# A pipelined decoder layer: one group of batch rows per loop turn in place of two

## The edit

Each engine's loop takes one group per turn, from 2 to NG - 2, where it took two; the iteration NG - 2, which was written out behind the loop, goes into it. The hint stays on the four engines that had it, at the same slot; SyncE still has none. The order of work inside an iteration, the buffers and the semaphores are the same.

```diff
 # SyncE
-            with nc.Fori(2, NG - 2, 2, engines=bass.OrderedEngineSet([sp.engine])) as g:
+            with sp.Fori(2, NG - 1) as g:
                 iteration(g, True, True, True, True)
-                iteration(g + 1, True, True, True, True)
-            iteration(NG - 2, True, True, True, True)
             iteration(NG - 1, True, False, True, True)
...
 # GpSimd; the same on ScalarE (act), TensorE (pe) and VectorE (dve)
-            with nc.Fori(2, NG - 2, 2, engines=bass.OrderedEngineSet([pool.engine]), hint_back_edge=True,
-                         head_slot={pool.engine: 0}) as g:
+            with nc.Fori(2, NG - 1, engines=bass.OrderedEngineSet([pool.engine]), hint_back_edge=True, head_slot={pool.engine: 0}) as g:
                 iteration(g, True, True, True, True)
-                iteration(g + 1, True, True, True, True)
-            iteration(NG - 2, True, True, True, True)
             iteration(NG - 1, True, False, True, True)
             iteration(NG, False, False, True, True)
             iteration(NG + 1, False, False, False, True)
```

More of the change, by code:

```diff
@@ L934, in _ @@
             iteration(1, True, True, True, False)
-            with nc.Fori(2, NG - 2, 2, engines=bass.OrderedEngineSet([act.engine]), hint_back_edge=True,
-                         head_slot={act.engine: 0}) as g:
+            with nc.Fori(2, NG - 1, engines=bass.OrderedEngineSet([act.engine]), hint_back_edge=True, head_slot={act.engine: 0}) as g:
                 iteration(g, True, True, True, True)
-                iteration(g + 1, True, True, True, True)
-            iteration(NG - 2, True, True, True, True)
             iteration(NG - 1, True, False, True, True)
@@ L1436, in _ @@
             iteration(1, True, True, True, False)
-            with nc.Fori(2, NG - 2, 2, engines=bass.OrderedEngineSet([pe.engine]), hint_back_edge=True,
-                         head_slot={pe.engine: 0}) as g:
+            with nc.Fori(2, NG - 1, engines=bass.OrderedEngineSet([pe.engine]), hint_back_edge=True, head_slot={pe.engine: 0}) as g:
                 iteration(g, True, True, True, True)
-                iteration(g + 1, True, True, True, True)
-            iteration(NG - 2, True, True, True, True)
             iteration(NG - 1, True, False, True, True)
@@ L1853, in _ @@
             iteration(1, True, True, True, False)
-            with nc.Fori(2, NG - 2, 2, engines=bass.OrderedEngineSet([dve.engine]), hint_back_edge=True,
-                         head_slot={dve.engine: 0}) as g:
+            with nc.Fori(2, NG - 1, engines=bass.OrderedEngineSet([dve.engine]), hint_back_edge=True, head_slot={dve.engine: 0}) as g:
                 iteration(g, True, True, True, True)
-                iteration(g + 1, True, True, True, True)
-            iteration(NG - 2, True, True, True, True)
             iteration(NG - 1, True, False, True, True)
```

## The computation

```python
x = x + mamba(layernorm(x))           # in-projection, conv of 4 taps, selective scan of 16 states, gate, out-projection
x = x + band_attention(layernorm(x), ctx)   # 8 heads of 16, |q - k| <= 64, times relu and the context
x = x + experts(layernorm(x))         # 8 experts of 16, the best 2 by softmax weight
```

```python
dA = jnp.exp(dt[..., None] * A[None, None])
dBx = (dt * uT)[..., None] * Bm[:, :, None, :]
_, hstates = jax.lax.associative_scan(combine, (dA, dBx), axis=1)   # h[t] = dA[t] * h[t-1] + dBx[t]
y = jnp.einsum('blin,bln->bli', hstates, Cm) + D * uT
```

## Baseline

| | before |
|---|---|
| median of three runs (lowest to highest) | 5232.07 us (5219.92 to 5234.57) |
| the profiled execution: its time, its span | 5223.07 us, 5221.2 us |
| TensorE (PE) busy | 4699.5 us, 90% |
| VectorE (DVE) busy | 4617.0 us, 88% |
| ScalarE (ACT) busy | 4384.6 us, 84% |
| GpSimd (POOL) busy | 4311.4 us, 83% |
| mean granted TensorE clock | 0.976 of full speed |
| instructions in the span | 141020 |

### One profiled run, no edit

One profiled execution on the slowest core, in us unless ns is written; L12 is line 12 of the kernel. 1 busy time (PEld: TensorE's weight loads), 2 busy tenths in 40 slices (PEclk: granted clock), 3 DMA queues, 4 the chain that ended last, 5 costly groups with the idle time before them and its releaser, 6 DMA issues. The chain is left out here.

```text
span 5221.2 us, 141020 instructions
## 1 busy us (share of the span) xinstructions
PE 4699.5 (90%) x51012; PEld 3370.9 (65%) x51012; DVE 4617.0 (88%) x6307; ACT 4384.6 (84%) x9314; POOL 4311.4 (83%) x3466
## 2 busy tenths in 40 slices
PE   4789999999999999999999999999999999998976
PEld 3566666666666666666666666666666666666653
DVE  2889999999999999999999999999999999998961
ACT  3788889888898888889988898988889888888862
POOL 2888888888898888888888888888889888888860
PEclk8899999999999999999999999999999999999986
DMA  3202222212222211222221222221222221122200
GB/s 118 74 29 79 70 76 78 78 41 74 72 71 78 78 58 56 72 74 78 74 78 36 78 69 78 78 78 41 73 72 70 78 78 57 57 72 71 66 13 7
DMA packets 114706, 350.31 MB, mean 67 GB/s; under 512 B 13056, under 2 KB 14848, under 8 KB 113920
## 3 DMA queue, kind: packets, MB, share of 16 engines
q1 hardware_dynamic: 114048, 341.51, 20.2%
HBM read 323.64 MB, written 17.83 MB: 65 GB/s over the span
## 5 line engine op out<-in xcount | busy, mean ns | idle before, releaser
L304 POOL TENSOR_TENSOR ring<-du,bc 128x512 f32<-128x512 f32 x2048 | 2594.2, 1284 | 622.0 <-PE ps L1128 408.5
L472 ACT ACTIVATE ps<-delta,a_neg 128x254 f32<-128x254 f32 x4096 | 1767.9, 467 | 38.3 <-DVE ring L1508 25.5
L313 POOL TENSOR_TENSOR ring<-ring,bc 128x512 f32<-128x512 f32 x1280 | 1703.3, 1337 | 109.1 <-DVE ring L1508 106.7
L1508 DVE TENSOR_TENSOR_SCAN ring<-ps,ring 128x512 f32<-128x512 f32 x1280 | 1549.1, 1215 | 102.6 <-ACT ps L472 83.6
L1128 PE MATMUL ps<-ident,ring 128*128 128x128 f32 x8192 | 1096.3, 278 | 46.8 <-POOL ring L313 41.6
L1128 PEld LDWEIGHTS ps<-ident,ring 128*128 128x128 f32 x8192 | 926.1, 142 | 253.2 <-issue 169.7
L1508 DVE TENSOR_TENSOR_SCAN ps<-ps,ring 128x512 f32<-128x512 f32 x768 | 933.6, 1216 | 116.5 <-ACT ps L472 109.7
L1492 DVE TENSOR_TENSOR ring<-ps,bc 128x512 f32<-128x512 f32 x768 | 527.7, 687 | 15.7
L627 ACT ACTIVATE probs_mem<-ps 128x768 f32<-128x768 f32 (+1 forms) x512 | 445.6, 911 | 105.7 <-PE ps L1072 99.5
L1196 PE MATMUL ps<-w_in,xt_a 128*128 128x256 f32 x2048 | 474.3, 386 | 16.1 <-DVE hc L1623 8.1
L1176 PE MATMUL ps<-xt_a,w_in 128*128 128x256 f32 x2048 | 472.0, 384 | 7.6 <-DVE hc L1623 4.1
(11 more groups left out here) (144 smaller groups left out, 6915.0 us busy)
## 6 DMA issues: line engine op xcount, KB each, us to landing
w_in<-in_w_in SPq DMA_DIRECT2D x256, 512.0 KB, 3.7
bc<-bc_rows SPq DMA_DIRECT2D x256, 512.0 KB, 5.1
x_new<-in_x SPq DMA_DIRECT2D x32, 512.0 KB, 7.4
x_res<-in_x SPq DMA_DIRECT2D x32, 512.0 KB, 6.7
enc<-in_ctx SPq DMA_DIRECT2D x64, 256.0 KB, 3.1
out<-x_att SPq DMA_DIRECT2D x32, 512.0 KB, 2.8
w_outp<-in_w_outp SPq DMA_DIRECT2D x1, 2048.0 KB, 8.1
bc_rows<-bc_sb SPq DMA_DIRECT2D x32, 32.0 KB, 1.5
```

Source lines behind the costliest of these rows:

```text
L304: nc.gpsimd.tensor_tensor(ring[:, s % RING, :].rearrange("p (n t) -> p n t", n=2), du[:, q % 2, (ic % 2) * NT:(ic % 2 + 1) * NT].rearrange ...
L313: nc.gpsimd.tensor_tensor(ring[:, s % RING, :], ring[:, s % RING, :], bc[:, s % RS, 2:4, :].rearrange("p a t -> p (a t)"), ALU.mult).then_ ...
L472: nc.scalar.activation(ps[:, s % DAR, (n % 2) * NT:(n % 2 + 1) * NT].rearrange("p (b t) -> p b t", b=GB)[:, :, 1:T], delta[:, ic, :].rearr ...
L1508: nc.vector.tensor_tensor_scan(state, ps[:, s % DAR, :], ring[:, s % RING, :], 0.0, ALU.mult, ALU.add).then_inc(h_done, 1)
```

## Forecast, written ahead of the run

A ring of engines waiting for each other's buffers was taken to set the time. With 15 more jumps at 0 us and prologue and drain unchanged, time before less a few microseconds at most gave 5230 us, between 5208 and 5272 us.

## Measured

The kernel now needs 3.0% more time.

| | before | after |
|---|---|---|
| median (lowest to highest, 4 runs each) | 5232.06 us (5219.92 to 5234.57) | 5391.35 us (5391.23 to 5409.65) |
| span of the profiled execution | 5221.2 us | 5389.5 us |
| TensorE busy | 4699.5 us | 4757.4 us |
| GpSimd idle for TensorE's sums (waits of times_b) | 408.5 us | 489.8 us |

The kernel became slower: the ratio is 1.0302, with a 95% interval from 1.0282 to 1.0322. That is 159.3 us, or 5.7 us for each of the 28 jumps back that each engine now makes.

The account below looks back on a forecast made before the run.

Parts of the forecast that it names:

- a ring: Steady part: no one engine sets the time; engines take turns waiting for each other's buffers, 154.7 us per one-group window.
- The hinted jumps of the kernel before: Group borders in the steady loop: claimed hidden, 154.7 us windows and 3.60 us of TensorE matmuls with or without a jump.
- SyncE's unhinted jumps: SyncE's jump back at the loop's end: claimed hidden too, although it has no hint, at 0 us each.
- 15 x 0 us: Loop's jumps back: each engine makes 28 where it made 13, and the 15 more were priced at 0 us each.
- The other side: Loop's jump back: shorter body moves it and halves hint-to-jump time; 28 jumps at 1.7 us, some 5278 us; slower chance 0.26.
- the slowest border that had a jump: Border from group 7 to 8: 156.37 us, 1.7 over the usual, taken as the worst price of a jump.
- a border without one: Border from group 26 to 27: 157.02 us, 2.3 over the usual; such hiccups were said not to belong to the jump.

## Looking back

### Why the prediction was wrong

**The main cause.** The time is TensorE's wait for its own code at the jump back. In the one-group kernel TensorE stood idle 28 times, once per jump, for 110.5 us in sum, and behind 26 of these stretches it resumed at half clock (granted clock 0.50). The profiled span grew by 168.3 us: 110.4 us of TensorE's idle time and 57.9 us of its busy time. It is not the number of groups per turn that does this but where the jump falls. TensorE's code comes in packets of 16 KB, blocks of 256 instructions, and in such an idle stretch just one of them arrived. The compiled body of one group has 3331 instructions, 13 blocks of 256 and three more, so its jump stands at slot 2 of a block, while the body of two groups had it at slot 253. With the loop's head placed at slot 128, which puts the jump at slot 130, and nothing else changed, the one-group kernel took 5243.26 us, 1.0006 times the kernel before (0.999 to 1.0022). With the head of the two-group loop at slot 5, which puts its jump at slot 2, that kernel took 5309.76 us, 1.0132 times (1.0116 to 1.0149).

**What held.** The engines do set the pace as a ring: TensorE's stop showed up as idle time of GpSimd (489.8 us of waits for TensorE's sums in place of 408.5 us), and behind one stop VectorE and ScalarE were busy for 0.04 and 0.00 of 2.0 us. The hinted jumps of the kernel before do cost nothing: TensorE stood idle at none of the 13. SyncE's unhinted jumps cost nothing that shows either, nor do those of the other three engines, also when there are 28: with only TensorE's head moved, all engines jumped 28 times, and the time was that of before.

**The step that failed.** The prediction priced the added jumps at nothing: "So the hinted jump is hidden, SyncE's unhinted one too, and 15 more cost 15 x 0 us." The zero was read rightly from the borders of groups with and without a jump, but it belongs to one place of the jump in the code, and the change moves the jump. The price of a jump is not a constant of the loop: it was 0 at slot 253 and at slot 130, 1.2 us at slot 26 (33 us over 28 jumps, one run) and 5.7 us at slot 2 (159.3 us over 28). And since the zero held for the 13 old jumps only, the cost came for all 28, not for the 15 added.

**The other side was named, at the wrong price.** The prediction had "the shorter body puts the jump elsewhere in the code and halves the time from hint to jump" with 1.7 us per jump, taken from the slowest border that had a jump, 5278 us in all. The first half was the mechanism. The second was not: with the loop's head at slot 128 the time from hint to jump is as short and the loss is gone. The 1.7 us had nothing to do with jumps; a border without one had 2.3 us. No jump of before was late, so its jumps could not give the price, but the loop's exit could: there TensorE waited 4.17 us, with one packet of code coming in, and its next eight matmuls took 5.29 us in place of 3.60. That is 5.9 us, close to the 5.7 us that each jump came to cost; the wait was 3.95 us on average (110.5/28), and the slower clock behind it came on top. The position could have been had ahead of the run as well: the number of instructions in the body, modulo the block, with the loop's head at slot 0.

**What stays open.** In each of the 28 stretches the packet started about 2.7 us, and had come about 1.8 us, ahead of the first matmul. So the stretches, 1.7 to 5.0 us long, differ by the time before the packet starts, and what sets that time is not shown. In one of them the 16 DMA engines were 97.2% busy with SyncE's loads on the other queue; whether the loads delay the code was not tried. With the jump at slot 26, five of the 24 stretches lasted 3.6 to 4.3 us and the others at most 2.3 us, and why is open. What starts the fetch is open too. By the trace's count of instructions, the block with the jump began 16.6 us ahead of the jump at slot 253, and the packet started about 0.6 us later; at slot 130 that block began some 11 us ahead, and in 26 of 28 turns the packet started only some 7 us later. The entry into the block alone does not tell when the fetch starts. A loop without the hint was not run with its jump at slot 130.

### What to carry to other kernels

A loop whose code is fetched anew in every turn pays for its jump back by where the jump stands in its fetch block, so count the body's instructions modulo 256 (on this kernel, with packets of 16 KB) whenever a loop's body changes length, and put the head where the jump lands well inside a block; here slots 130 and 253 were free, slot 26 cost 0.6% in one run, and slot 2 cost 3%. A border that costs nothing in the profile of before proves that this jump is hidden at this place, not that jumps are free; what a block that comes late costs can stand in that profile all the same, at the loop's exit. The place to see the wait at a jump is the first instruction of the body: idle time put down to "issue", as often as the loop turns, with a packet on the instruction queue inside it.

### What the runs showed of the hardware that was not expected

- The stops cost TensorE more than the time for which it stood. The 28 stretches sum to 110.5 us, and its busy time was 57.9 us longer than before, with a granted clock of 0.50 behind 26 of them. Behind those of 1.74 and 2.34 us the clock stayed at 1.00, as it did behind one of 3.65 us with the jump at slot 26. That kernel, with 35.8 us of such stretches, was busy for 4716.8 us, where the one with the jump at slot 130, which has none, was busy for 4713.5 us. The Trainium skill ("TensorE: Matmul & The Clock Gate", section "Part 1: The HAM clock gate (the "warmup" mystery)") says that the gate passes either half of the clock's pulses or all of them; the windows with 0.50 and 1.00 agree.
- One group per turn did save instruction fetches, on the queue that didn't matter. From 600 to 4900 us the kernel before has 208 packets on q14; after, from 600 to 5000 us, that queue has no row at all. By the count of the compiled program the bodies of VectorE and ScalarE shrink from 873 and 921 instructions to 442 and 469. The packets of q14 are of 8 KB (1.98 MB in 242), 128 instructions; the long bodies are 7 and 8 of them, 15 a turn, and the 208 packets stand in 13.9 turns (4300 us of 309.4 us each), 15.0 a turn. That the short bodies then stay in place is an inference, since the trace doesn't name the engine of q14; it bought no time, as the kernel with TensorE's loop head moved to slot 128 shows (1.0006 times the kernel before).
- How far ahead the loop's head is fetched depends on where the jump stands. With the jump at slot 253 the packet started about 18 us before the turn's first matmul, at slot 130, in 26 of 28 turns, 5 to 7 us before it, and at slot 2, in 26 of 28 turns, only when TensorE had gone idle.
